# Ratio through the low-rank transposes, column-group projection and block-ordered output product in a gated mixture-of-experts stage

## The diff under test

The ratio of the two weights is no longer spread over the partitions by four f32 products against the identity. VectorE splits it into three bf16 parts, which ride as three more columns (96 to 98) through the bf16 transposes; one bf16 product with a matrix of zeros and ones (`ratio_rows`) then makes the spread ratio from the transposed rows, one step later, and ScalarE copies it ahead of the relus. The projection takes the weights as the stationary side, padded to 32 columns, one column group for each tile; its rows go to SBUF by a ScalarE copy and are turned by one f32 transpose in `ff_back`. The output product's loops are swapped: feature blocks outside, tiles inside.

```diff
-PROJ = LORA_E + LR
+PROJ = 32
+LP = 6 * LR + 3
...
@@ GpSimd, once: zeros behind the projection weights
+                    pool.memset(wga_s[:, LORA_E + LR:PROJ], 0.0).then_inc(ff["pad"], 1)
@@ ScalarE, ff_back
                 k = j - 2
                 if here(k):
+                    act.wait_ge(ff["ratio_pe"], k + 1)
+                    if k >= 1:
+                        act.wait_ge(ff["h2"], FC * k)
+                    copy(ratio_T, banks[:, 3, :]).then_inc(ff["ratio"], 1)
                     for fc in range(FC):
                         act.wait_ge(ff["z1_pe"], FC * k + fc + 1)
...
                     act.wait_ge(ff["rest"], 2 * k + 2)
                     copy(parts[:, :, 5, :], rest).then_inc(ff["parts"], 1)
-                    act.wait_ge(ff["ratio_pe"], k + 1)
-                    if k >= 1:
-                        act.wait_ge(ff["h2"], FC * k)
-                    copy(ratio_T, banks[:, 3, :]).then_inc(ff["ratio"], 1)
+                k = j
+                if here(k):
+                    act.wait_ge(ff["rows_pe"], k + 1)
+                    if k >= 1:
+                        act.wait_ge(ff["proj_pe"], k)
+                    copy(proj_rows, banks[:, 0, 0:128]).then_inc(ff["rows"], 1)
+                k = j - 1
+                if here(k):
                     act.wait_ge(ff["lora_pe"], k + 1)
...
-                    copy(lora_T(k), banks[0:96, 2, :].bitcast(BF16)).then_inc(ff["lora"], 1)
+                    copy(lora_T(k), banks[0:LP, 2, :].bitcast(BF16)).then_inc(ff["lora"], 1)
@@ VectorE, ff_front
-                    if k >= 1:
-                        dve.wait_ge(ff["ratio_pe"], k)
-                    dve.tensor_reduce(r_ratio, e3(r_pick), AX_X, ALU.add).then_inc(ff["ratio_w"], 1)
+                    link(dve.tensor_reduce(r_ratio, e3(r_pick), AX_X, ALU.add))
+                    if k >= 1:
+                        dve.wait_ge(ff["lora_pe"], k)
+                    link(dve.tensor_copy(ratio_part(0), r_ratio))
+                    link(dve.tensor_tensor(r_rest, r_ratio, ratio_part(0), ALU.subtract))
+                    link(dve.tensor_copy(ratio_part(1), r_rest))
+                    if k == 0:
+                        dve.memset(low_parts[:, CHUNK:2 * CHUNK, 6 * LR:LP], 0.0)
+                    dve.tensor_tensor(ratio_part(2), r_rest, ratio_part(1), ALU.subtract).then_inc(ff["ratio_w"], 1)
@@ TensorE, ff_front: output product, ratio, projection
-                    for i in range(CHUNK):
-                        for fc in range(FC):
-                            if i == 0:
-                                pe.wait_ge(ff["h"], FC * k + fc + 1)
+                    for fc in range(FC):
+                        pe.wait_ge(ff["h"], FC * k + fc + 1)
+                        for i in range(CHUNK):
                             ins = pe.matmul(banks[:, 7, i * D:(i + 1) * D],
                                             h_s(k)[:, fc * W + i * D:fc * W + (i + 1) * D],
-                                            wo_s[:, fc * 128:(fc + 1) * 128], start=(fc == 0), stop=(fc == FC - 1))
+                                            wo_s[:, fc * 128:(fc + 1) * 128], start=(fc + i == 0), stop=(fc == FC - 1),
+                                            skip_group_check=True)
...
                     pe.wait_ge(ff["lora"], k + 1)
-                    lv = lora_T(k).rearrange("p (v m) -> p v m", v=2)
+                    lv = lora_T(k)[0:96].rearrange("p (v m) -> p v m", v=2)
+                    if k >= 1:
+                        pe.wait_ge(ff["ratio"], k)
+                    pe.matmul(banks[:, 3, :], ratio_rows[0:LP, 0:1].broadcast_to([LP, 128]), lora_T(k)[:, 0:W],
+                              start=True, stop=True).then_inc(ff["ratio_pe"], 1)
...
                     pe.wait_ge(ff["lnT"], k + 1)
-                    if k >= 1:
-                        pe.wait_ge(ff["proj"], k)
+                    pe.wait_ge(ff["pad"], 1)
                     for i in range(CHUNK):
-                        ins = pe.matmul(banks[:, 1, i * PROJ:(i + 1) * PROJ], f_lnT(k)[:, i * D:(i + 1) * D],
-                                        wga_s, start=True, stop=True)
-                    ins.then_inc(ff["proj_pe"], 1)
+                        ins = pe.matmul(banks[i * PROJ:(i + 1) * PROJ, 0, 0:128], wga_s,
+                                        f_lnT(k)[:, i * D:(i + 1) * D], start=True, stop=True)
+                    ins.then_inc(ff["rows_pe"], 1)
@@ TensorE, ff_back
+                    pe.wait_ge(ff["parts"], k + 1)
                     pe.wait_ge(ff["ratio_w"], k + 1)
-                    if k >= 1:
-                        pe.wait_ge(ff["ratio"], k)
-                    for i in range(CHUNK):
-                        ins = pe.matmul(banks[:, 3, i * D:(i + 1) * D],
-                                        r_ratio[:, i:i + 1].broadcast_to([128, 128]), ident, start=True, stop=True)
-                    ins.then_inc(ff["ratio_pe"], 1)
-                    pe.wait_ge(ff["parts"], k + 1)
...
                         ins = pe.transpose(lb[:, m, :], lp[:, m, :], ident_b[:, :])
                     ins.then_inc(ff["lora_pe"], 1)
+                k = j
+                if here(k):
+                    pe.wait_ge(ff["rows"], k + 1)
+                    if k >= 1:
+                        pe.wait_ge(ff["proj"], k)
+                    pe.transpose(banks[:, 1, 0:128], proj_rows, ident).then_inc(ff["proj_pe"], 1)
```

More of the change, by code:

```diff
@@ L83, in flamingo_kernel @@
         ident_b = sb("ident_b", 128, BF16)
+        ratio_rows = sb("ratio_rows", 2, BF16)
         stat = sb("stat", 2 * CHUNK * 6)
@@ L181, in flamingo_kernel @@
         h2_s = H[:, 4096:6144]
-        lora_T = lambda k: H[0:96, 6144 + (k % 2) * 512:6656 + (k % 2) * 512].bitcast(BF16)
+        lora_T = lambda k: H[0:LP, 6144 + (k % 2) * 512:6656 + (k % 2) * 512].bitcast(BF16)
         wi_s = H[:, 8192:8704]
         wo_s = H[:, 8704:9216]
-        wga_s = H[:, 9216:9236]
+        wga_s = H[:, 9216:9216 + PROJ]
         lb_raw = H[0:96, 9728:10240]
@@ L189, in flamingo_kernel @@
         lb_part = H[0:96, 10752:11008].bitcast(BF16)
-        proj = lambda k: H[:, 11008 + (k % 2) * 80:11008 + (k % 2) * 80 + 80]
+        proj = lambda k: H[:, 11008 + (k % 2) * 128:11136 + (k % 2) * 128]
+        proj_rows = H[:, 13312:13440]
         T0 = 11264
@@ L205, in flamingo_kernel @@
         l_rest = H[:, T0 + 512:T0 + 640]
-        l_parts = H[:, T0 + 640:T0 + 1024].bitcast(BF16)
+        l_parts = H[:, T0 + 640:T0 + 640 + 4 * LP].bitcast(BF16)
+        r_rest = H[:, T0 + 1040:T0 + 1044]
         h_s = lambda k: A[:, 10240 + (k % 2) * 2048:12288 + (k % 2) * 2048]
@@ L237, in flamingo_kernel @@
         fnames = ("hi mid rest stats ln lnT_pe lnT proj_pe proj low parts lora_pe lora exp_in exp lb z1_pe z2_pe h1 h2 "
-                  "o_pe y ratio_w ratio_pe ratio h").split()
+                  "o_pe y ratio_w ratio_pe ratio h rows_pe rows pad").split()
         ff = {n: sem(f"ff_{n}") for n in fnames}
@@ L409, in _ @@
                     sp.dma_start(wo_s, wo_t).then_inc(lora_in, 16)
-                    sp.dma_start(wga_s, wg_a).then_inc(lora_in, 16)
+                    sp.dma_start(wga_s[:, 0:LORA_E + LR], wg_a).then_inc(lora_in, 16)
                     for i in range(6):
@@ L735, in ff_back @@
                 rest = l_rest.rearrange("p (m c) -> p m c", c=LR)
-                parts = l_parts.rearrange("p (m six c) -> p m six c", m=2 * CHUNK, six=6)
+                parts = l_parts.rearrange("p (m c) -> p m c", c=LP)[:, :, 0:6 * LR].rearrange(
+                    "p m (six c) -> p m six c", six=6)
                 k = j - 1
@@ L907, in _ @@
             dve.wait_ge(consts_in, 16)
+            dve.memset(ratio_rows[0:96, :], 0.0)
+            dve.memset(ratio_rows[96:128, :], 1.0)
             dve.tensor_copy(ident_b[:, :], ident).then_inc(ident_b_ready, 1)
@@ L1045, in _ @@
             m16 = lambda ap: ap.rearrange("p (m c) -> p m c", c=LR)
-            parts = lambda i: l_parts.rearrange("p (m six c) -> p m six c", m=2 * CHUNK, six=6)[:, :, i, :]
+            low_parts = l_parts.rearrange("p (m c) -> p m c", c=LP)
+            parts = lambda i: low_parts[:, :, LR * i:LR * i + LR]
+            ratio_part = lambda i: low_parts[:, 0:CHUNK, 6 * LR + i]
             def ff_front(j):
@@ L1052, in ff_front @@
                     pk = proj(k).rearrange("p (t c) -> p t c", c=PROJ)
-                    pp = banks[:, 1, 0:CHUNK * PROJ].rearrange("p (t c) -> p t c", c=PROJ)
+                    pp = banks[:, 1, 0:128].rearrange("p (t c) -> p t c", c=PROJ)
                     dve.tensor_tensor(pk[:, :, 0:LORA_E], pp[:, :, 0:LORA_E],
                                       spread(row_c[:, 256:260], 1, CHUNK), ALU.add)
-                    dve.tensor_copy(pk[:, :, LORA_E:PROJ], pp[:, :, LORA_E:PROJ]).then_inc(ff["proj"], 1)
+                    dve.tensor_copy(pk[:, :, LORA_E:LORA_E + LR], pp[:, :, LORA_E:LORA_E + LR]).then_inc(ff["proj"], 1)
                     dve.wait_ge(ff["proj"], k + 1)
```

(6 more changed lines are left out.)

## The program it belongs to

```python
logits = x @ Wg.T + bg                                  # 4 experts
scores = softmax(logits);  topv, topi = top_k(scores, 2)
w = sum(one_hot(topi, 4) * topv[..., None], axis=-2)
base = x @ Wi.T                                         # 512 hidden features
lora_low = einsum("bsd,erd->bser", x, A)                # 4 experts of rank 4
lora = einsum("bser,efr->bsef", lora_low, B)
h = relu(base[:, :, None, :] + lora)
out = einsum("bse,bsed->bsd", w, einsum("bsef,df->bsed", h, Wo))
```

## Where the time went without the edit

| | before |
|---|---|
| median of 3 runs (all) | 529.09 us (523.55, 529.09, 529.12) |
| profiled execution, its own time | 520.83 us |
| its span in the profile | 519.0 us |
| PE / PEld busy | 413.0 / 331.3 us (80% / 64%) |
| DVE / ACT / POOL busy | 328.5 / 295.3 / 202.5 us |
| PE busy and granted clock, 460 to 480 us | 20.00 of 20.00 us, 1.00 |
| PE busy and granted clock, 500 to 519 us | 13.16 of 19.00 us, 0.89 |

### Its profile

The page is one execution under the profiler, slowest core; times in us unless marked ns, Lnnn a source line. Parts: engine busy times, 40 slices in busy tenths (PEclk is TensorE's granted clock), DMA queues, the critical chain, the costliest instruction groups (busy, mean ns, idle before and its releaser), DMA issues. The chain is left out here.

```text
span 519.0 us, 18611 instructions
## 1 busy us (share of the span) xinstructions
PE 413.0 (80%) x7878; PEld 331.3 (64%) x7878; DVE 328.5 (63%) x933; ACT 295.3 (57%) x604; POOL 202.5 (39%) x448
## 2 busy tenths in 40 slices
PE   1777596936899888889677877778978899999995
PEld 0455465425799787845566767666756757777664
DVE  3678467593667776762645455657876378777632
ACT  2496667424666887777243443468885266665430
POOL 4457765276001433321001112374565057433343
PEclk9999788986799998999999999999998579999998
DMA  7921000000000224302000000020100000000110
GB/s 205 234 81 41 3 19 0 3 1 1 3 4 21 79 76 97 75 3 71 14 4 4 5 4 6 4 58 23 43 22 1 2 1 21 21 21 22 30 32 20
DMA packets 21650, 17.80 MB, mean 34 GB/s; under 512 B 1888, under 2 KB 18656, under 8 KB 21312
## 3 DMA queue, kind: packets, MB, share of 16 engines
q1 hardware_dynamic: 21568, 16.62, 12.2%
HBM read 14.51 MB, written 2.10 MB: 32 GB/s over the span
## 5 line engine op out<-in xcount | busy, mean ns | idle before, releaser
L557 ACT ACTIVATE region_a<-banks 128x1024 f32<-128x1024 f32 (+2 forms) x41 | 36.0, 891 | 39.7 <-PE banks L1391 20.2
L531 POOL TENSOR_TENSOR region_a<-region_h 128x512 f32<-128x512 f32 x32 | 39.9, 1267 | 42.2 <-DVE region_h L1113 42.0
L511 POOL COPY region_r<-region_x 32x256 f32<-32x256 f32 x64 | 25.2, 394 | 68.2 <-PE banks L1311 65.3
L540 POOL TENSOR_TENSOR x_res<-x_res,w_att 128x128 f32<-128x128 f32 x32 | 14.0, 458 | 79.8 <-DVE w_att L1031 79.4
L1023 DVE COPY region_t<-banks 64x1024 f32<-64x1024 f32 x16 | 19.6, 1228 | 33.3 <-PE banks L1443 32.0
L557 ACT ACTIVATE region_h<-banks 128x512 f32<-128x512 f32 (+2 forms) x40 | 29.6, 777 | 18.2 <-PE banks L1529 9.2
L1311 PE MATMUL banks<-region_h,region_r 64*64 64x64 f32 x1024 | 38.8, 221 | 1.2 <-issue 1.2
L1391 PE MATMUL banks<-shared,region_r 128*64 128x128 bf16 x1024 | 33.6, 220 | 7.6 <-issue 5.4
L557 ACT ACTIVATE region_t<-banks 64x1024 f32<-64x1024 f32 x16 | 16.3, 1017 | 37.6 <-PE banks L1443 34.5
L1311 PEld LDWEIGHTS banks<-region_h,region_r 64*64 64x64 f32 x1024 | 35.8, 137 | 1.7 <-issue 1.7
L1391 PEld LDWEIGHTS banks<-shared,region_r 128*64 128x64 bf16 x1024 | 29.5, 110 | 10.7 <-issue 6.4
(11 more groups left out here) (203 smaller groups left out, 1104.2 us busy)
## 6 DMA issues: line engine op xcount, KB each, us to landing
x_res<-in_x SPq DMA_DIRECT2D x8, 256.0 KB, 8.6
region_h<-in_ctx SPq DMA_DIRECT2D x8, 256.0 KB, 3.7
region_a<-in_w_down_router SPq DMA_DIRECT2D x16, 128.0 KB, 3.1
region_t<-in_ctx SPq DMA_DIRECT2D x8, 256.0 KB, 3.0
out_x<-x_res SPq DMA_DIRECT2D x8, 256.0 KB, 2.3
region_h<-in_b_up SPq DMA_DIRECT2D x2, 512.0 KB, 8.0
region_h<-in_a_up SPq DMA_DIRECT2D x2, 512.0 KB, 11.8
region_t<-in_a_down SPq DMA_DIRECT2D x8, 128.0 KB, 3.0
```

What stands on the lines that cost most here:

```text
L511: pool.tensor_copy(dst, src).then_inc(xbd_pool, 1)
L531: pool.tensor_tensor(h_s(k)[:, part], h1_s[:, part], h2_s[:, part], ALU.add).then_inc(ff["h"], 1)
L557: return act.activation(dst, src, ACT.Copy)
```

## Measured

Run time went up by 1.2%.

| | before | after |
|---|---|---|
| median of 20 runs each | 523.78 us (516.78 to 529.12) | 528.80 us (522.46 to 535.51) |
| ratio after / before | | 1.0117, 95% interval 1.0079 to 1.0156 |
| profiled execution, its own time | 520.83 us | 532.53 us |
| its span | 519.0 us | 530.7 us |
| interval between two starts of GpSimd's sums, steady steps | 11.49 us | 11.80 us |

What follows compares the result with a forecast made beforehand. TensorE bounds the steady step at 11.49 us, until a chain through GpSimd, VectorE and ScalarE takes over at 11.95. +2.8, -3.3 and -1.3 sum to -1.8: 527.3 us, set to 526.0 for downward spread, range 517 to 532.

Steps and rivals of the forecast that it cites:

- a longer chain in the steady steps: Last stage: four VectorE operations and a ScalarE copy lengthen each of six steps by 0.46 us, +2.8 us in sum.
- a second chain: Steady last-stage steps: GpSimd's sums, VectorE's routing, ScalarE's copies and relu grow to 11.95 us, above TensorE's 11.49 us step.
- VectorE's first operation on two SBUF inputs: Steady last-stage step: VectorE's L1063 is held until GpSimd ends its four sums, ending at 475.92 against 475.88.
- the end would gain 3.3 us by the block order: Kernel's end: only four output products wait for the last sum, not thirteen of sixteen; about 1.5 us instead of 4.80.
- the step ahead of it 1.3: Step before the end, with no new routing: loses the ratio products and a wait of 0.42 us, -1.3 us.
- The shorter projection gives little: TensorE in the last stage: the shorter projection saves little, since the next product waits for ScalarE's relu anyway; no size given.
- The way to a slower kernel: Six steps: TensorE's new wait of almost 1 us lowers its clock, about 2 us each, near 537; chance of slower 0.13.

## Review

### Why the prediction was wrong

It gave 526.0 us, most likely within 1%, with a range of 517 to 532: a little faster. Its terms were +2.8 us for a longer chain in the steady steps, -3.3 and -1.3 at the end, -1.8 in all. The change made the kernel slower instead, by 1.2%, about 6 us, clear of its interval. That the median, 528.80 us, still lies near 526.0 is luck: the prediction started from 529.09 us, the median of three runs, and twenty runs of the kernel before have 523.78.

- That a second chain through GpSimd's sums, VectorE's routing and ScalarE's copies would take over the steady step: right. It was put at 11.95 us and measured 11.80, against 11.49 before. Moving ScalarE's ratio copy into its idle time made it 11.32 us, moving VectorE's four split operations behind the subtraction 11.10, and both together 10.6, with TensorE busy again for 39.53 of 40.00 us.
- That this chain costs 2.8 us in six steps: about right in sum, where the clock stayed at 1.00, and split wrongly. With the projection put back alone the six intervals from the first start of GpSimd's sums to the seventh took 72.49 us, against 69.54 before: 2.95 more, of which 1.3 in the first and 0.32 in each steady one, not 0.46. In the first two steps outside the attention stage VectorE takes statistics of later chunks, 2.4 us, ahead of the routing, and TensorE waits 2.5 to 2.8 us for the relu, not 1.
- That VectorE's first operation on two SBUF inputs is held until GpSimd's sums end: right. In a steady step it ends 0.04 us after them (468.37 behind 468.33), and it takes 0.17 us in the second step, where it comes after the sums. The Trainium skill, SBUF — State Buffer, section "Who interferes with whom", says that such an instruction contends with GpSimd for a port that only one can hold; the trace agrees.
- That the end would gain 3.3 us by the block order and the step ahead of it 1.3: right. From the last sums to the last output row it fell from 11.02 to 7.39 us, and the last interval from 11.48 to 10.13. The loop swap alone on the kernel before gave a ratio of 0.9881.
- The failed step is "The shorter projection gives little", with no term in the sum: it costs. Its rows pass through ScalarE's queue and an extra transpose, and inside the attention stage, for which the prediction had no term at all, TensorE waited 1.27 us for them. With the projection put back alone the ratio was 0.9985, about -0.8 us, near the -1.8 that the other terms add up to; with the new projection it was 1.0117. This one part took about 1.3%, 6.9 us: the difference between the small gain that was forecast and the loss that was measured. 2 to 4 us of it were seen in the attention stage; where the rest lies stays open.
- The way to a slower kernel, that the new wait lowers TensorE's clock, was named but tied to the waits of 1 us in all six steps and priced near 537. Those left the clock at 1.00. In the changed kernel's profile it fell behind the waits of the first two steps, whose intervals were 15.82 and 13.45 us there; with 28 idle products (their output is never read) put into those two waits they were 13.26 and 11.81 and the ratio was 1.0047, so up to 0.7%, roughly, may lie here. The Trainium skill, TensorE: Matmul & The Clock Gate, section "What's actually happening", says that the throttled state is the default and activity releases it; the trace agrees where the clock fell (granted clock 0.50 behind the wait of 2.58 us), though behind 2.81 us with the old projection it stayed at 1.00.

The main cause of the measured outcome: the change put four VectorE operations (0.8 us) and a ScalarE copy (0.6 us) into the loop from one step's sums to the next. Before, the relu in this loop had 0.67 us to spare, waiting for TensorE; now TensorE waits 1.00 us for the relu, and what the change saves on TensorE cannot show. Taking both out of the loop, with all the work still done, moved the ratio to the kernel before from 1.0117 to 0.9877, about 12.6 us. By the profiles 6.9 us of it are shorter intervals at full clock: from the first to the seventh sums it took 72.30 us with the two long waits filled by idle products, and 65.45 us with both moves. The rest is not located; the granted clock of the first steps, which differs from one execution to the next, may be part of it. The rerouted projection is the second cause, of about 1.3%, and the one that the prediction left out. The two do not simply add up: both moves made up for the whole loss with the new projection still in place, and a kernel with both moves and the old projection was not tried. Nor is a gain shown for the new ways of the ratio and the projection: the loop swap alone gave 0.9881, all three parts with both moves 0.9877.

### What to carry to other kernels

When work moves from the busiest engine to others, write out the loop that closes over the other engines' queues, in each engine's written order, and count its slack; an operation of 0.2 us on an engine that is 60% busy is dear if it stands in that loop, and free a few instructions later. Price the odd steps at the start and end of a pipeline apart from the steady one, and give each part of a change a term of its own: a shorter product whose result takes a detour through another engine's queue is not free. Where an engine idles for 1.3 us waiting for one semaphore, as ScalarE does here in each step, that is the place for a copy that is already due.

### What was unexpected of the hardware

Waits of about the same length did not always lower TensorE's clock: behind 2.58 us it was 0.50 in the changed kernel's profile, and behind 2.81 and 2.60 us it stayed at 1.00 with the old projection. Within one execution, with ScalarE's ratio copy moved, it stayed at 1.00 behind a wait of 2.36 us and was 0.63 behind one of 1.98. The stages that no kernel here changes spread as well: they ended between 349.5 and 356.4 us after the start in eight profiles (start of GpSimd's last row additions of the layer before).
